# Linear attention of the first layer: unrolled chunks in a hand-made order, running sums in PSUM, products with f innermost

**Trace summary.** How to read it: one execution, slowest core, us unless ns; L and a number is a source line. 1 busy time by engine, 2 the same in 40 slices (tenths; PEclk the granted TensorE clock), 3 DMA queues, 4 the chain that set the end, 5 groups by cost and what they waited for, 6 DMA issues and landing times. The chain is left out here.

```text
span 1889.4 us, 36851 instructions
## 1 busy us (share of the span) xinstructions
PE 1490.5 (79%) x12856; PEld 886.1 (47%) x12856; DVE 1204.2 (64%) x2774; ACT 721.2 (38%) x1064; POOL 467.2 (25%) x749
## 2 busy tenths in 40 slices
PE   4666569999999957748998998998984666399697
PEld 3333336666656633322333333343333554199497
DVE  3776645555555458858776776776745896456367
ACT  2111112222222214354655655665673332414314
POOL 1554420000000013342232231221222333234501
PEclk8777779999999978886998998999997787599899
DMA  4000000000000003343011121120002212612203
GB/s 130 15 0 0 0 0 1 0 0 0 0 0 0 1 25 122 105 124 55 19 34 22 19 36 19 19 36 19 2 2 91 78 67 82 151 42 55 46 3 48
DMA packets 91951, 69.24 MB, mean 37 GB/s; under 512 B 50080, under 2 KB 72480, under 8 KB 91552
## 3 DMA queue, kind: packets, MB, share of 16 engines
q1 hardware_dynamic: 90992, 66.75, 14.4%
q10 hardware_dynamic: 816, 0.59, 0.1%
HBM read 43.79 MB, written 23.13 MB: 35 GB/s over the span
## 5 line engine op out<-in xcount | busy, mean ns | idle before, releaser
L1044 DVE TENSOR_REDUCE MP<-PS 128x1 f32<-128x512 f32 (+3 forms) x768 | 383.8, 552 | 145.6 <-PE PS L1188 91.3
L1161 ACT ACTIVATE PT<-PS 128x1024 f32<-128x1024 f32 (+3 forms) x384 | 291.8, 812 | 164.2 <-PE PS L1234 163.4
L1184 PE MATMUL PS<-KS,QS 96*128 96x512 bf16 (+3 forms) x768 | 241.8, 349 | 45.2 <-DMA KS<-qk_parts 21.4
L1234 PE MATMUL PS<-QS,KS 99*128 99x512 bf16 (+3 forms) x768 | 190.0, 331 | 21.1 <-ACT PT L1161 14.0
L1117 POOL TENSOR_SCALAR_AFFINE_SELECT PT<-PT 128x256 f32<-128x256 f32 x256 | 102.3, 407 | 399.8 <-ACT PT L1161 398.1
L582 DVE TENSOR_TENSOR HH<-PS,SG 128x1024 f32<-128x1024 f32 x72 | 88.2, 1225 | 145.4 <-PE PS L676 134.5
L1184 PEld LDWEIGHTS PS<-KS,QS 96*128 96x128 bf16 x768 | 72.0, 99 | 225.4 <-DVE MP L1044 121.5
L1211 PE MATMUL PS<-PT,VG 128*32 128x512 f32 (+3 forms) x1536 | 166.0, 504 | 6.4 <-POOL PT L1117 5.6
L630 ACT ACTIVATE SG<-PS 128x1024 f32<-128x1024 f32 x72 | 72.9, 1023 | 253.7 <-PE PS L670 253.7
L659 PEld LDWEIGHTS PS<-WD,HH 128*128 128x128 f32 x1152 | 138.7, 192 | 30.6 <-issue 30.6
L676 PE MATMUL PS<-HT,WU 128*128 128x512 f32 x288 | 136.5, 596 | 11.0 <-DVE HH L582 11.0
(11 more groups left out here) (273 smaller groups left out, 2615.1 us busy)
## 6 DMA issues: line engine op xcount, KB each, us to landing
future_v<-VF SPq DMA_DIRECT2D x8, 1024.0 KB, 4.2
VF<-future_v SPq DMA_DIRECT2D x8, 1024.0 KB
qk_parts<-PARTS SPq DMA_DIRECT2D x24, 256.0 KB, 2.6
QS<-qk_parts SPq DMA_DIRECT2D x96, 64.0 KB
KS<-qk_parts SPq DMA_DIRECT2D x96, 64.0 KB
XR<-ht_mid SPq DMA_DIRECT2D x8, 512.0 KB, 18.8
h<-H SPq DMA_DIRECT2D x8, 256.0 KB, 2.4
H<-h SPq DMA_DIRECT2D x8, 256.0 KB
```

What stands on the lines that cost most here:

```text
L1044: nc.vector.reduce_max(c.MP[:, t, half, h:h + 1], c.PS[:, max_bank(u), 0:w], X_AXIS).then_inc(max_taken, 1)
L1161: nc.scalar.activation(c.PT[:, u % 2, p, :, 0:w], c.PS[:, 2 * p:2 * p + 2, 0:w], ACT.Exp).then_inc(exp_done, 1)
L1184: last = nc.tensor.matmul(c.PS[:, bank, 0:w], c.QS[0:KM, slot, h, t * P:(t + 1) * P], c.KS[0:KM, slot, h, 512 * half:512 * half + w], star ...
L1234: mm = nc.tensor.matmul(c.PS[:, h, 0:w], c.KS[0:KA, g, h, s * P:(s + 1) * P], c.QS[0:KA, g, h, first:first + w], start=True, stop=True)
```

**Starting point.**

| | before |
|---|---|
| time, median of 3 runs | 1892.92 us (1886.78 to 1895.11) |
| the profiled execution, its own time | 1891.08 us |
| its span | 1889.4 us |
| granted TensorE clock, mean | 0.891 |
| TensorE matmul busy | 1490.5 us (79%) |
| VectorE busy | 1204.2 us (64%) |
| ScalarE busy | 721.2 us (38%) |
| GpSimd busy | 467.2 us (25%) |

**Task.**

```python
    def _L0_attn_ref(x, wq, bq, wk, bk, wv, bv, wo, bo):
        B, N, D, DHAT, H = (2, 256, 128, 64, 16)
        F = DHAT // H
        G = D // H
        def _phi(x):
            return jax.nn.elu(x) + 1.0
        def _linear_attention(Q, K, V):
            kv = jnp.cumsum(jnp.einsum('bhtf,bhtg->bhtfg', K, V), axis=2)
            Z = 1.0 / (jnp.einsum('bhtf,bhtf->bht', Q, jnp.cumsum(K, axis=2)) + 1e-06)
            out = jnp.einsum('bhtf,bhtfg->bhtg', Q, kv) * Z[..., None]
            return out
        Bx, Nx, Dx = x.shape
        Q = (x @ wq + bq).reshape(Bx, Nx, H, F).transpose(0, 2, 1, 3)
        K = (x @ wk + bk).reshape(Bx, Nx, H, F).transpose(0, 2, 1, 3)
        V = (x @ wv + bv).reshape(Bx, Nx, H, G).transpose(0, 2, 1, 3)
        Q, K = (_phi(Q), _phi(K))
        out = _linear_attention(Q, K, V)
        out = out.transpose(0, 2, 1, 3).reshape(Bx, Nx, Dx)
        return out @ wo + bo
...
    x = L0_attn_x
    mod = (_silu(L0_c) @ L0_wmod).reshape(L0_c.shape[0], 6, 1, -1)
    sa, ca, ga, sb, cb, gb = (mod[:, 0], mod[:, 1], mod[:, 2], mod[:, 3], mod[:, 4], mod[:, 5])
...
    h = _layernorm(x, axis=-1) * (1 + ca) + sa
    x = x + ga * _L0_attn_ref(h, L0_attn_wq, L0_attn_bq, L0_attn_wk, L0_attn_bk, L0_attn_wv, L0_attn_bv, L0_attn_wo, L0_attn_bo)
    h = _layernorm(x, axis=-1) * (1 + cb) + sb
    x = x + gb * _L0_ffn_ref(h, L0_ffn_router_w, L0_ffn_w_gate, L0_ffn_w_up, L0_ffn_w_down, L0_ffn_sw_gate, L0_ffn_sw_up, L0_ffn_sw_down, L0_ffn_gate_w)
...
```

**Change tried.** The loops over the chunks are written out, and each engine's instructions of neighbouring chunks are interleaved by hand: the next chunk's normalization, turning and projection stand among the products, reductions and divisions of the present one. KVSUM and GpSimd's additions to it are gone: the four PSUM banks of the key-value sums are not started anew. A chunk adds UPTO x KVP, VectorE reads the sums, and then LOWER x KVP (the strictly other triangle) completes the chunk's full sum in the bank. KVP has two buffers. The products are laid out h, g, f instead of h, f, g, so that the reduction over f reads neighbouring elements; it is one instruction for two batches. The clamp of q and k to min(x, 0) on VectorE is gone: ScalarE computes exp(x) and relu(x), and VectorE min(exp, 1) + relu. The PSUM banks of the turned and projected data are dealt out differently. Lines that are taken out are left out here as "...", as they stand in the kernel above.

```diff
--- before.py
+++ after.py
@@ -132,6 +132,9 @@
             nc.gpsimd.affine_select(out=c.UPTO[:, :], in_=c.ONES[:, :], compare_op=ALU.is_ge,
                                     fill=0.0, base=0, pattern=[[1, P]], channel_multiplier=-1)
+            nc.gpsimd.affine_select(out=c.LOWER[:, :], in_=c.ONES[:, :], compare_op=ALU.is_ge,
+                                    fill=0.0, base=-1, pattern=[[-1, P]], channel_multiplier=1)
             nc.gpsimd.affine_select(out=c.LATER[:, :], in_=c.ZERO[:, :], compare_op=ALU.is_ge,
                                     fill=-1e30, base=0, pattern=[[-1, P]],
                                     channel_multiplier=1).then_inc(masks, 1)
@@ -278,25 +281,21 @@
     H, F, G = 16, 4, 8
...
+    names = ("stats", "moments", "var_eps", "rstd", "normed", "turned", "h_ready", "qkv_mm", "qkv_out", "exp", "phi",
+             "kv_dve", "kv_pool", "cum_mm", "low_mm", "k_sum", "prod", "red", "den", "rec", "o", "o_turned", "o_out",
+             "proj", "y", "gated", "res")
+    s = {n: m.sem("la_" + n) for n in names}
     X4 = c.X[:, :, :].rearrange("p (b n) d -> p b n d", b=B)
...
+    nth = lambda i, h: 2 * i + h + 1
+    two = lambda bank, o, n: c.PS[:, bank, o:o + 2 * n].rearrange("p (b n) -> p b n", b=2)
+    hgf = lambda t: t.rearrange("p (h g f) -> p h g f", h=H, f=F)
+    def kv_product(engine, i, b):
+        k = c.PHI[:, b, 64:128].rearrange("p (h f) -> p h f", f=F).unsqueeze(2)
+        v = c.QKV[:, b, 128:256].rearrange("p (h g) -> p h g", g=G).unsqueeze(3)
+        return engine.tensor_tensor(hgf(c.KVP[:, i % 2, b, :]), bcast(k, [P, H, G, F]), bcast(v, [P, H, G, F]),
+                                    ALU.mult)
     with nc.Block() as block:
@@ -308,162 +307,261 @@
         @block.vector
         def _(dve):
...
+            def stats(i):
+                if i:
+                    dve.wait_ge(s["moments"], nth(i - 1, 1))
+                for h, _, batches in HALF_BATCHES:
                     for b in batches:
...
+                        ins = nc.vector.bn_stats(c.ST[:, b, :], X4[:, b, i, :])
+                    ins.then_inc(s["stats"], 1)
+                if i:
+                    dve.wait_ge(s["normed"], nth(i - 1, 1))
+                for h, _, batches in HALF_BATCHES:
+                    dve.wait_ge(s["stats"], nth(i, h))
                     for b in batches:
...
+                        ins = nc.vector.bn_aggr(c.MV[:, b, :], c.ST[:, b, :])
+                    ins.then_inc(s["moments"], 1)
+            def apply(i):
+                for h, _, batches in HALF_BATCHES:
+                    dve.wait_ge(s["rstd"], nth(i, h))
+                    if i:
+                        dve.wait_ge(s["turned"], nth(i - 1, h))
+                    for b in batches:
+                        ins = nc.vector.tensor_scalar(c.XN[:, b, :], X4[:, b, i, :], c.MV[:, b, 0:1],
+                                                      c.RSTD[:, b:b + 1], ALU.subtract, ALU.mult)
+                    ins.then_inc(s["normed"], 1)
+            def biased(i, h):
+                half = HALF_BATCHES[h][1]
+                dve.wait_ge(s["qkv_mm"], nth(i, h))
+                if i:
+                    dve.wait_ge(s["kv_dve"], nth(i - 1, h))
+                    dve.wait_ge(s["kv_pool"], nth(i - 1, h))
+                nc.vector.tensor_tensor(c.QKV[:, half, :], two(h, 0, 256), bcast(c.BQKV[:, :].unsqueeze(1), [P, 2, 256]),
+                                        ALU.add).then_inc(s["qkv_out"], 1)
+            def features(i, h):
+                half, batches = HALF_BATCHES[h][1:]
+                dve.wait_ge(s["exp"], nth(i, h))
+                if i:
+                    dve.wait_ge(s["prod"], nth(i - 1, h))
+                    dve.wait_ge(s["k_sum"], nth(i - 1, h) + 1)
+                nc.vector.scalar_tensor_tensor(c.PHI[:, half, :], c.NEG[:, half, :], 1.0, c.POSV[:, half, :],
+                                               ALU.min, ALU.add).then_inc(s["phi"], 1)
+                dve.wait_ge(s["phi"], nth(i, h))
+                if i >= 2:
+                    dve.wait_ge(s["low_mm"], nth(i - 2, h))
+                kv_product(nc.vector, i, batches[0]).then_inc(s["kv_dve"], 1)
+            def products(i, h):
+                half, batches = HALF_BATCHES[h][1:]
+                dve.wait_ge(s["cum_mm"], nth(i, h))
+                if i:
+                    dve.wait_ge(s["red"], 2 * nth(i - 1, h))
+                for b in batches:
+                    q = c.PHI[:, b, 0:64].rearrange("p (h f) -> p h f", f=F).unsqueeze(2)
+                    nc.vector.tensor_tensor(hgf(c.PROD[:, b, :]), hgf(c.PS[:, 4 + b, :]), bcast(q, [P, H, G, F]),
+                                            ALU.mult)
+                nc.vector.tensor_tensor(c.KPROD[:, half, :], two(h, 0, 64), c.PHI[:, half, 0:64], ALU.mult
+                                        ).then_inc(s["prod"], 1)
+            def outputs(i, h):
+                half, batches = HALF_BATCHES[h][1:]
+                den = slice(h * 2 * H, (h + 1) * 2 * H)
+                dve.wait_ge(s["prod"], nth(i, h))
+                if i:
+                    dve.wait_ge(s["o"], nth(i - 1, h))
+                nc.vector.tensor_reduce(c.DEN[:, den], c.KPROD[:, half, :].rearrange("p b (h f) -> p (b h) f", f=F),
+                                        X_AXIS, ALU.add).then_inc(s["red"], 1)
+                nc.vector.tensor_reduce(c.NUM[:, half, :].rearrange("p b n -> p (b n)"),
+                                        c.PROD[:, half, :].rearrange("p b (n f) -> p (b n) f", f=F),
+                                        X_AXIS, ALU.add).then_inc(s["red"], 1)
+                dve.wait_ge(s["red"], 2 * nth(i, h) - 1)
+                nc.vector.tensor_scalar_add(c.DEN[:, den], c.DEN[:, den], 1e-6).then_inc(s["den"], 1)
+                dve.wait_ge(s["den"], nth(i, h))
+                nc.vector.reciprocal(c.REC[:, den], c.DEN[:, den]).then_inc(s["rec"], 1)
+                dve.wait_ge(s["rec"], nth(i, h))
+                dve.wait_ge(s["red"], 2 * nth(i, h))
+                if i:
+                    dve.wait_ge(s["o_turned"], nth(i - 1, h))
+                nc.vector.tensor_tensor(c.O[:, half, :].rearrange("p b (h g) -> p (b h) g", g=G),
+                                        c.NUM[:, half, :].rearrange("p b (h g) -> p (b h) g", g=G),
+                                        bcast(c.REC[:, den].unsqueeze(2), [P, 2 * H, G]), ALU.mult
+                                        ).then_inc(s["o"], 1)
+            def projected(i, h):
+                half = HALF_BATCHES[h][1]
+                dve.wait_ge(s["proj"], nth(i, h))
+                if i:
+                    dve.wait_ge(s["res"], nth(i - 1, h))
+                nc.vector.tensor_tensor(c.Y[:, half, :], two(2 + h, 0, D), bcast(c.BO[:, :].unsqueeze(1), [P, 2, D]),
+                                        ALU.add).then_inc(s["y"], 1)
+            stats(0)
+            apply(0)
+            stats(1)
+            for h in range(2):
+                biased(0, h)
+            for h in range(2):
+                features(0, h)
+            for i in range(NC):
+                more = i + 1 < NC
+                products(i, 0)
+                if more:
+                    apply(i + 1)
+                products(i, 1)
+                outputs(i, 0)
+                if more:
+                    biased(i + 1, 0)
+                outputs(i, 1)
+                if more:
+                    biased(i + 1, 1)
+                    features(i + 1, 0)
+                    features(i + 1, 1)
+                projected(i, 0)
+                if i + 2 < NC:
+                    stats(i + 2)
+                projected(i, 1)
         @block.gpsimd
         def _(pool):
...
+            nc.gpsimd.memset(c.KSUM[:, :, :], 0.0).then_inc(s["k_sum"], 1)
+            def rstd(i):
+                for h, half, _ in HALF_BATCHES:
+                    pool.wait_ge(s["moments"], nth(i, h))
+                    if i:
+                        pool.wait_ge(s["rstd"], nth(i - 1, h))
+                    nc.gpsimd.tensor_tensor(c.VE[:, half], c.MV[:, half, 1], c.EPS[:, half], ALU.add
+                                            ).then_inc(s["var_eps"], 1)
+                    pool.wait_ge(s["var_eps"], nth(i, h))
+                    if i:
+                        pool.wait_ge(s["normed"], nth(i - 1, h))
+                    nc.gpsimd.tensor_tensor(c.RSTD[:, half], c.VE[:, half], c.HALF[:, half], ALU.pow
+                                            ).then_inc(s["rstd"], 1)
+            def product(i, h):
+                pool.wait_ge(s["phi"], nth(i, h))
+                if i >= 2:
+                    pool.wait_ge(s["low_mm"], nth(i - 2, h))
+                kv_product(nc.gpsimd, i, HALF_BATCHES[h][2][1]).then_inc(s["kv_pool"], 1)
+            rstd(0)
+            rstd(1)
+            for h in range(2):
+                product(0, h)
+            for i in range(NC):
+                for h, half, _ in HALF_BATCHES:
```

(107 more changed lines are left out.)

62 lines of the change are left out of this document (removed).

**Forecast.** No engine was full; a serial chain set each 27.6 us chunk. New stage 27.6 + 7 x 18.5 = 157 us, 64 us less, giving 1,829 us, range 1,806 to 1,856 us.

**Outcome.** Change in run time: -4.2%.

| | before | after |
|---|---|---|
| time, median | 1893.38 us (1886.78 to 1895.11, 4 runs) | 1812.65 us (1811.04 to 1815.52, 4 runs) |
| ratio | | 0.9581, 95% interval 0.9568 to 0.9595 |
| the profiled execution, its own time | 1891.08 us | 1812.12 us |
| its span | 1889.4 us | 1810.3 us |
| granted TensorE clock, mean of the span | 0.891 | 0.905 |

The kernel became 80.7 us faster by the medians. Between the two profiled executions the span fell by 79.1 us: the stage of the change alone gave 82.4 us, 1.3 us came from an earlier start, and 4.5 us were given back behind it, where no instruction differs. The windows of the kernel after are first one chunk, from its first product with q to that of the next chunk, and then the whole stage; each row has the busy time of TensorE, its weight loads, VectorE, ScalarE and GpSimd, and then the granted clock.

A forecast was written before the change was run, and what follows sets the result against it.

The forecast's parts named there:

- A serial chain in the old order: Linear attention stage before: each 27.6 us chunk runs as one serial chain, no engine full; VectorE idle 8.5 us a chunk.
- the period of a chunk: Linear attention stage after: 18.5 us a chunk, from about 15.4 us of VectorE work and some 3 us of remaining chain.
- some 3 us of waits: Per chunk: last features, GpSimd's product, prefix matmuls to next products, with the output projection ahead in TensorE's queue.
- One old period: Filling and draining the interleaved stage: 27.6 us, added to seven new periods of 18.5 us.
- TensorE's work: Per chunk in the stage: 16.8 us nearly bounds the new period; denser work, better clock, about 14 us expected.
- the removed work: VectorE per chunk: clamps 0.6 us, strided reduction about 1.4 us, stalls from GpSimd's running sum 1.65 us.
- GpSimd's running sum: Output product in the stage: takes 1,250 ns against 425 ns for another 128x256 operation; difference 13.2 us, 1.65 us a chunk.
- The strided reduction: VectorE in the stage: 1,047 ns for 512 elements against 692 ns for a plain pass; about 1.4 us for four.
- Later stages unchanged: Everything behind the linear attention stage was to stay as it was.
- The way to be slower: Unrolled code and in-order queues make waits; TensorE at half clock, 29 us a chunk, about 1,904 us; slower: chance 0.02.

**Why the prediction was right, and where its sizes were off.**

**The main cause.** The kernel became 80.7 us faster (ratio 0.9581), and the linear attention alone 82.4 us. Two thirds of that is the changed arithmetic: put into the old order of work, with the sums in PSUM, f innermost and relu on ScalarE, it brought 57.4 us of the stage. The hand-made order is worth the other 25.0 us. Taken the other way round, the new order with the old arithmetic brought 28.3 us, and the new arithmetic on top of it 54.1. The largest piece of the arithmetic is the running sum in PSUM: with that sum alone put back into SBUF, added by GpSimd, the stage grew by 38.3 us; with the strided reduction alone put back, by 14.3. That leaves 1.5 us of the 54.1 for the clamp and relu, if the pieces add up; these were not tried alone.

**A serial chain in the old order, with no engine full: right.** VectorE's idle time in the stage fell from 70.9 to 21.4 us. The waits for the two projections, 26.4 and 16.5 us, are 2.8 and 2.1 us now, and in the kernel with the old arithmetic in the new order they were gone as well (2.4 and 2.1 us): that is the doing of the order alone.

**The step that was mis-sized: the period of a chunk.** The prediction gave 18.5 us, from 15.4 us of VectorE's work and some 3 us of waits. Measured were 15.97 us, with 15.13 us of work and 0.84 us of waits. The work was sized well. The waits were not: the output projection stands ahead of the next sums in TensorE's queue, as the prediction said, but in a middle chunk TensorE is through with both some 0.2 us before VectorE, still busy with the features, the projected rows and the next statistics, comes to read the sums, and it runs at its upper clock (1.00). The seven periods took 110.4 us in all, where 7 x 18.5 is 129.5: 19.1 us too much. One old period, 27.6 us, for filling and draining was close: 141.2 - 110.4 = 30.8 us. The prediction of 1,829 us was 16.4 us too high.

**TensorE's work: about 14 us a chunk at a better clock, measured 12.42 us at 1.00.** In the stage of the kernel before, the granted clock was 0.75. In one of its chunks TensorE stood idle for 4.2 us ahead of the second half's output, and the output projection behind it took 1.92 us; in a chunk of the kernel after it took 1.16 us. The clock went with the arithmetic more than with the order: 0.91 with the new arithmetic in the old order, 0.75 with the old arithmetic in the new. This is how the removed work paid twice. In the old order, it took 33.3 us off VectorE's work and 24.0 us off its waits. Of these waits, 14.7 us were those for the two projections (26.4 to 17.2 and 16.5 to 11.0 us), whose matmuls did not change but ran faster: the eight of a projection to q, k and v took 3.75 us at a clock of 0.50 in most chunks before, and 1.97 us at 1.00 there. The kernel before shows both paces for the same eight matmuls, 1.96 us in a chunk where the clock was 1.00. Which part of the new arithmetic keeps the clock up no run separates.

**What the prediction credited to the removed work was too little.** It counted 3.7 us of work a chunk, 30 us in all, and gave the rest of the 64 us, some 34, to the order. With the new arithmetic in the order of before, the stage was 57.4 us shorter, and the order added 25.0. So it is partly luck that the total came out near: one share was too small and the other too large. The work itself was sized well, 30 us against 33.3. What its sum left without a price are the waits that the arithmetic shortens. One is the wait for the sums: it said that the LOWER products, which replace the ONES products, leave the start of the chain, and put no microseconds to it; in the old order this wait fell from 9.3 to 1.1 us. The other is the faster TensorE in the waits for the two projections, the 14.7 us above. In the new order the same wait for the sums weighs more: with the running sum alone put back into SBUF it rose from 4.9 to 36.7 us. That holds both the ONES products (1.7 us of one wait of 2.84 us) and a slower TensorE.

**GpSimd's running sum holds VectorE: right, and shown.** The prediction read it from an output product of 1,250 ns, where another operation of its size took 425 ns. With an addition of the same size on GpSimd, on a tile that nobody reads, the stage grew by 21.6 us and VectorE's busy time by 16.8 us, with not one instruction more on VectorE. In four chunks the output product took 2.2 to 2.3 us again in place of 0.42, as it had in the kernel before. The Trainium skill says in "SBUF — State Buffer", section "SBUF: two separate sides", that VectorE and GpSimd share a pair of ports under an exclusive lock, held for a whole instruction, and that on VectorE's side it is wanted by operations in a two-port mode or, against a GpSimd instruction that reads SBUF, with two inputs in SBUF. The traces agree with that rule: XN, the normalization (a tensor with scalars), ended at 94.45 us of the kernel with that addition, behind a run of GpSimd's instructions that ended at 94.37; PHI, the features (two inputs in SBUF), took 1.29 us instead of 0.41 beside GpSimd's product of 1.57 us; the products out of PSUM and the reductions, beside an addition of 2.36 us, kept their times.

**The strided reduction: the estimate of 1.4 us a chunk was near.** With it alone put back, the stage grew by 14.3 us, 1.8 us a chunk. One pass over 1,024 neighbouring elements takes 1,206 ns, where the prediction had counted 692 ns for each 512.

**Later stages unchanged: nearly.** They gave back 4.5 us, with the same instructions. How much they can move shows in the kernel before with its loops only written out: the stage did not change (223.2 us), and the kernel was 14.9 us slower than the kernel before that ran beside it, for which no cause was found.

**The way to be slower did not come.** TensorE at half its clock was to bound the chunk at 29 us; it ran at the full one in the steady chunks. Even the worst mixture that ran, old arithmetic in the new order at a clock of 0.75, took 22.7 us a chunk on average.

**What to carry to other kernels.**

An addition on GpSimd is not free merely because GpSimd is idle: ask which of VectorE's operations will stand beside it, and move a running sum into the accumulator where the next product already goes. When chunks are interleaved, check the removed work and the order in both pairings; here they were 57 and 25 us, and 24 of those 57 us had looked like waiting. Once VectorE fills the period, every microsecond of its work counts in full: a layout in which the reduction reads neighbours paid 14 us and cost the products nothing.

**What the hardware showed unexpectedly.**

- The same addition on GpSimd (2.34 us), with the shorter operations around it, stretched the four operations of the normalization XN to 4.08 us in one place (2.14 us without it, 1.10 us beside an idle GpSimd), and next to nothing 3 us later. In the kernel after, GpSimd still holds VectorE: XN takes 15.2 us in the stage, and 10.5 us with the same arithmetic in the old order; PHI, the features, takes 853 ns for a size that another product does in 425 ns, 6.8 us for sixteen.
- A reduction over f with a step of 8 elements took 1,046 ns for 512 elements; side by side, 1,024 took 1,206 ns. The products of k with v took 692 ns with v broadcast innermost and with k broadcast innermost alike.
- Seven fewer table loads on ScalarE, 8 us of its time, changed next to nothing in the stage (223.6 and 223.2 us): its idle time ahead of the loads and the transposed data rose by about as much, from 18.4 to 28.7 us.
- The same instructions behind the stage took 1,629 to 1,646 us, depending on the kernel ahead of them. A change of 1% of the whole time can't be read from the whole time alone here.
